# First context of the softmax attention loaded and split in the queries stage of a two-layer gated cross-attention block

## What was changed

The tiles of the raw and of the split context, with the semaphores of their load and split, are held over both stages. In the queries stage SyncE loads the context of batch 0, and GpSimd splits all of it behind its part of the normalisation. In the attention stage the load and the three splits of batch 0 are left out; batches 1 to 31 do as before.

```diff
+def load_context(sp, a, K, b):
+    v = a["ctxT"][bass.ds(b, 1), :, :].rearrange("b (k p) s -> p (b k) s", p=P)
+    sp.dma_start(K["a_rawT"][:, :, :], v).then_inc(K["a_ctx_in"], 16)
...
 def queries(nc, a, K):
...
+        @block.sync
+        def _(sp):
+            load_context(sp, a, K, 0)
+
         @block.gpsimd
         def _(pool):
             norm_pool(pool, n)
+
+            for g in range(KG):
+                cols = slice(g * GW, (g + 1) * GW)
+                pool.wait_ge(K["a_ctx_in"], 16)
+                pool.tensor_copy(K["a_ctxT"].hi[:, :, cols], K["a_rawT"][:, :, cols]).then_inc(K["a_c_hi"][g], 1)
+                pool.wait_ge(K["a_c_hi"][g], 1)
+                pool.tensor_tensor(K["a_ctxT"].lo[:, :, cols], K["a_rawT"][:, :, cols],
+                                   K["a_ctxT"].hi[:, :, cols].bitcast(F32), ALU.subtract).then_inc(K["a_c_lo"][g], 1)
...
 def softmax_attention(nc, a, K):
...
-        rawT = c.sb("a_rawT", [P, KC, S])
+        rawT, ctxT = K["a_rawT"], K["a_ctxT"]
...
-        ctxT = c.parts("a_ctxT", [P, KC, S])
...
-        ctx_in, q_in, q_masked = c.sem("a_ctx_in"), c.sem("a_q_in"), c.sem("a_q_masked")
-        c_hi, c_lo = each("c_hi", KG), each("c_lo", KG)
+        q_in, q_masked = c.sem("a_q_in"), c.sem("a_q_masked")
+        ctx_in, c_hi, c_lo = K["a_ctx_in"], K["a_c_hi"], K["a_c_lo"]
...
-                load(b + 1)
+                load_context(sp, a, K, b + 1)
...
             turn_queries(0)
-            load(0)
             load_codes(0)
             batch(0, first=True)
...
                     if w[0] == "C":
-                        split(of, int(w[1]))
+                        if not isinstance(of, int) or of:
+                            split(of, int(w[1]))
...
             K["qT"] = K["attT"]
+            held = Core(nc, until_attention)
+            K["a_rawT"], K["a_ctxT"] = held.sb("a_rawT", [P, KC, S]), held.parts("a_ctxT", [P, KC, S])
+            K["a_ctx_in"] = held.sem("a_ctx_in")
+            K["a_c_hi"], K["a_c_lo"] = ([held.sem(f"a_c_{m}{g}") for g in range(KG)] for m in ("hi", "lo"))
             queries(nc, a, K)
             softmax_attention(nc, a, K)
```

More of the change, by code:

```diff
@@ L1302, in _ @@
         def _(sp):
-            def load(b):
-                v = a["ctxT"][bass.ds(b, 1), :, :].rearrange("b (k p) s -> p (b k) s", p=P)
-                sp.dma_start(rawT[:, :, :], v).then_inc(ctx_in, 16)
             def turn_queries(b):
```

## The computation

```python
x = x + jnp.tanh(g_xattn[0]) * _L0_xattn_ref(_layernorm(x), ctx_2048, ...)   # linear attention
x = x + jnp.tanh(g_ffn[0]) * _L0_ffn_ref(_layernorm(x), ...)                 # 8 experts, top 2
x = x + jnp.tanh(g_xattn[1]) * _L1_xattn_ref(_layernorm(x), ctx_2048, ...)   # softmax attention
x = x + jnp.tanh(g_ffn[1]) * _L1_ffn_ref(_layernorm(x), ...)                 # 4-bit weights
return x                                             # x: (32, 56, 256), ctx_2048: (32, 1500, 256)

def _L1_xattn_ref(x, cond, wq, bq, wkv, bkv, wp, bp):   # 16 heads of 16
    q = _qdq(x) @ _qdq(wq).T + bq                       # _qdq: int8 fake quantisation of each row
    k, v = jnp.split(cond @ wkv.T + bkv, 2, axis=-1)
    attn = jax.nn.softmax(jnp.einsum('bnhd,bmhd->bhnm', q, k) * scale, axis=-1)
    o = jnp.einsum('bhnm,bmhd->bnhd', attn, v).reshape(B, N, C)
    return _qdq(o) @ _qdq(wp).T + bp
```

## Baseline

| | |
|---|---|
| median of 3 (range) | 3044.72 us (3043.29 to 3047.26) |
| profiled execution: time, span of the trace | 3053.78 us, 3052.1 us |
| busy share of the span: PE, PEld, DVE, ACT, POOL | 94%, 81%, 70%, 55%, 54% |
| first instruction of the queries stage, of the softmax attention | 1117.89 us, 1169.73 us |
| landing of `a_rawT` (32 loads of 1500 KB), median from issue | 6.2 us |
| landing of `a_q_now` (64 loads of 28 KB), median from issue | 1.9 us |

### Its profile

The page is one execution under the profiler, slowest core; times in us unless marked ns, Lnnn a source line. Parts: engine busy times, 40 slices in busy tenths (PEclk is TensorE's granted clock), DMA queues, the critical chain, the costliest instruction groups (busy, mean ns, idle before and its releaser), DMA issues. The chain is left out here.

```text
span 3052.1 us, 59607 instructions
## 1 busy us (share of the span) xinstructions
PE 2858.9 (94%) x20910; PEld 2462.7 (81%) x20910; DVE 2143.7 (70%) x3318; ACT 1692.9 (55%) x3055; POOL 1652.5 (54%) x1801
## 2 busy tenths in 40 slices
PE   5999999998879956999999999999999999997999
PEld 3999999998546634888888888888888888876998
DVE  4888888886412253777777777878777787775664
ACT  2666666664112213666666666666666666652443
POOL 3888888885221113556656566565555656532322
PEclk9999999999889987999999999999999999997999
DMA  4555455443711121101111011111101111004000
GB/s 137 150 150 147 143 148 152 141 146 83 224 47 46 45 57 46 60 30 59 50 39 58 30 59 34 54 53 35 59 29 59 50 39 59 29 14 166 7 7 13
DMA packets 110936, 225.23 MB, mean 74 GB/s; under 512 B 32800, under 2 KB 81040, under 8 KB 106864
## 3 DMA queue, kind: packets, MB, share of 16 engines
q1 hardware_dynamic: 105536, 215.86, 23.2%
q0 software_dynamic: 3216, 8.29, 0.8%
q10 hardware_dynamic: 2112, 0.12, 0.1%
HBM read 193.24 MB, written 27.33 MB: 72 GB/s over the span
## 5 line engine op out<-in xcount | busy, mean ns | idle before, releaser
L1562 DVE TENSOR_TENSOR a_probT<-a_p,a_probT 125x448 fp32r<-125x448 f32 x768 | 459.1, 617 | 155.0 <-ACT a_probT L1495 151.9
L1495 ACT CAST a_probT<-a_p 125x448 fp32r<-125x448 f32 x768 | 395.7, 537 | 255.8 <-PE a_p L1679 254.6
L1556 DVE TENSOR_REDUCE a_mxs<-a_s 112x1 f32<-112x1500 f32 x256 | 439.8, 1718 | 96.5 <-PE a_s L1667 93.0
L1694 PE MATMUL a_o<-a_probT,a_val 125*64 125x224 f32 x3072 | 473.2, 277 | 1.7 <-DVE a_probT L1562 0.9
L1679 PE MATMUL a_p<-ident,a_prob 112*125 112x112 f32 x3072 | 438.6, 274 | 2.5 <-DVE a_probT L1562 2.3
L1679 PEld LDWEIGHTS a_p<-ident,a_prob 112*125 112x125 f32 x3072 | 387.7, 188 | 43.7 <-issue 26.7
L1488 ACT ACTIVATE a_prob<-a_s,a_mxs 112x1500 f32<-112x1500 f32 x256 | 389.5, 1521 | 15.6 <-DVE a_mxs L1556 14.5
L1694 PEld LDWEIGHTS a_o<-a_probT,a_val 125*64 125x64 f32 x3072 | 337.8, 136 | 38.0 <-issue 24.5
L443 POOL TENSOR_TENSOR l_rows_lo<-l_raw,l_rows_hi 125x512 fp32r<-125x512 f32 x192 | 273.2, 1423 | 105.4 <-ACT l_rows_hi L478 105.4
L1412 POOL TENSOR_TENSOR a_two<-a_picked 64x224 f32<-64x224 f32 x128 | 84.1, 657 | 434.5 <-DVE a_picked L1574 434.5
L446 POOL TENSOR_TENSOR l_phik_lo<-l_phif,l_phik_hi 125x512 fp32r<-125x512 f32 x192 | 297.4, 1549 | 11.9 <-ACT l_phik_hi L484 11.9
(11 more groups left out here) (309 smaller groups left out, 7355.6 us busy)
## 6 DMA issues: line engine op xcount, KB each, us to landing
l_rawT<-in_ctxT SPq DMA_DIRECT2D x32, 1500.0 KB, 6.1
a_rawT<-in_ctxT SPq DMA_DIRECT2D x32, 1500.0 KB, 6.2
l_raw<-in_ctx SPq DMA_DIRECT2D x32, 1344.0 KB
e_wall<-in_L_ffn_w_gate_up SPq DMA_DIRECT2D x8, 1024.0 KB, 14.3
W_hi<-w_out_hi SPq DMA_DIRECT2D x32, 192.0 KB, 2.4
W_lo<-w_out_lo SPq DMA_DIRECT2D x32, 192.0 KB, 2.4
l_raw<-in_ctx SPq DMA_DIRECT2D x32, 156.0 KB
e_xb<-sorted_x SPq DMA_DIRECT2D x35, 129.0 KB, 2.0
```

The source lines that it names most:

```text
L1495: act.copy(p_target(j, f, 0), p_source(i)).then_inc(p_hi[i], 1)
L1556: dve.tensor_reduce(mxs[:, j:j + 1], s_bank[0:TT, :, 0:GW], AX.XY, ALU.max, negate=True).then_inc(max_done, 1)
L1562: dve.tensor_tensor(p_target(j, f, 1), p_source(i), p_target(j, f, 0).bitcast(F32), ALU.subtract).then_inc(p_read[i], 1)
L1694: mm = pe.matmul(o_bank[0:2 * PW, at:at + 2 * TT], flat(val[:, ch, j, :, :]), flat(probT[j % 2][:, ch, :, :]), start=(ch == 0), stop=(ch = ...
```

## On the chip

Change in run time: -0.27%.

| | before | after |
|---|---|---|
| median (range), 9 runs each | 3047.28 us (3043.04 to 3048.10) | 3037.51 us (3035.16 to 3040.26) |
| ratio after / before, 95% interval | | 0.9973 [0.9963, 0.9983] |
| profiled execution, span of its trace | 3052.1 us | 3037.3 us |

The change makes the kernel faster by 0.27%, some 8.2 us (0.0027 x 3047), with an interval of 5.2 to 11.3 us. The two traces differ by 14.8 us in span, but 8.0 us of that lie ahead of the queries stage (first instruction at 1117.89 before, 1109.85 after), in stages that the change does not touch. So the traces are compared from the start of the queries stage on.

What follows compares the result with a forecast made beforehand. Nothing was taken as throughput-bound at the attention head; load and split delayed the first scores. Taking them off that chain gained 17 us, with the barrier under 1 us and queries-stage splits free: 3028 us, from 3020 to 3037.

Steps and rivals of the forecast that it cites:

- TensorE stands idle for the first context: Head of the attention stage: nothing is bound by throughput, and first scores start only at 1197.28 after GpSimd's load wait and splits.
- the first scores would come 13 to 19 us sooner: Head of the attention stage: first scores start between 1178 and 1184.5 instead of 1197.28; 17 us taken.
- the gain is kept to the end: Behind the first scores TensorE is almost always busy, so their earlier start should last to the kernel's end.
- the added barrier: A barrier that the change adds, put at under 1 us.
- 24 key matmuls: Ahead of the first scores, from 1171.5: end at about 1183 at 1.2 GHz, or 1177 to 1178 at 2.4 GHz.
- the last key part: Ahead of the first scores: some 1.5 us added to the end of the key matmuls.
- GpSimd has nothing to do: Queries stage after 1127.6: about 10 us of splitting should end long before the stage, whose end other engines set.
- its sentence on what could go the other way: GpSimd's splits slow VectorE in the queries stage by 10 us, and batches cost more: about 3052 us; slower had chance 0.04.
- The other price in that sentence: Attention stage: earlier loads and moved tiles cost a few tenths of a microsecond in each of 31 batches.

## Looking back

### Why the prediction was wrong

**The main cause.** The forecast was a gain of some 17 us, and 8.2 were measured. The change is worth some 16.5 us at the head of the attention stage and gives back some 8 us in the queries stage. There GpSimd's six split operations (10.2 us) run beside the 16 tensor_scalars with which VectorE normalises `x`, and VectorE, which sets the length of that stage, takes 13.48 us for them instead of 5.26. With the same splits started only when VectorE had finished, the kernel took 3029.8 us, 16.8 under the kernel before (3045.6 in that series; the differences follow the ratio over all runs, not the medians); with the load and the splits added to the queries stage and nothing gained behind it, 3053.2, which is 7.3 over. The two add up to -9.5, and the whole change measured -8.2, with an interval from -11.3 to -5.2.

**What held.** The prediction said that TensorE stands idle for the first context, and that the first scores would come 13 to 19 us sooner, 17 as its best value: from the start of the attention stage to the first scores the traces show 27.55 us before and 11.11 after, 16.4 less. It said that the gain is kept to the end behind that; with the splits out of VectorE's way 16.8 us arrive at the end. It put the added barrier under 1 us; TensorE's wait ahead of its first matmul of the feed-forward, which lies behind that barrier, went from 3.35 us before to 3.71 after:

```profile
2750.00 1.93 PE L2008 MATMUL f_s<-ident,attT 128*112 128x128 f32 x8 [3.35 <-PEq L95]
```

```profile
2734.58 1.93 PE L2021 MATMUL f_s<-ident,attT 128*112 128x128 f32 x8 [3.71 <-PEq L95]
```

That 17 came so close to 16.4 is in part luck. The forecast let 24 key matmuls run through, at one clock or the other, and added 1.5 us for the last key part behind them. In the trace after they last 9.07 us, from 1171.20 to 1180.27, with a granted clock that is at neither level throughout (0.85 in the mean of that stretch); 1.54 us of that is a wait for VectorE's key part between the 12th and the 13th, and the first scores follow the last only 0.22 us later.

**The step that failed.** The forecast put the splits into the queries stage at no cost: "GpSimd has nothing to do" there, "so about 10 us of splitting should end long before that stage does, whose end VectorE, TensorE and ScalarE set". The splits do end long before, at 1129.72 of 1169.38. But an engine with nothing to do is not an engine whose work is free: it can stand in the way of the one that sets the pace. The price appears in the forecast only in its sentence on what could go the other way, as 10 us, and was left out of the sum; taken into it alone, it gives 3038, and 3037.5 were measured. With the 8.2 us that VectorE lost, the 17 become 9. The other price in that sentence, a few tenths of a microsecond in each of 31 batches, did not come: from the start of the first scores to that of the last the traces show 1532.8 us before and 1533.8 after.

**How the wait looks.** The 16 normalising operations after, in two windows (us, VectorE busy with their count, then clock and DMA): while GpSimd splits, and behind it.

```profile
1119.62:1129.72 10.10, 10.10 (x6) 0.50 0.00 0
1129.72:1133.13 3.41, 3.38 (x11) 0.50 0.00 0
```

One operation lies in both windows. So six VectorE operations meet the six of GpSimd, one each, and the other ten come behind them. Their durations (ns min/median/max, first and last start), and the sixth by itself:

```profile
L146 DVE TENSOR_SCALAR q_xn<-x,n_mv,n_rstd x6: 1097/1774/2451, 1119.6 to 1127.4; 112x256 f32<-112x256 f32 x6
L146 DVE TENSOR_SCALAR q_xn<-x,n_mv,n_rstd x10: 397/399/401, 1129.8 to 1132.7; 112x256 f32<-112x256 f32 x10
1127.42 2.45 DVE L146 TENSOR_SCALAR q_xn<-x,n_mv,n_rstd 112x256 f32<-112x256 f32 x1
```

The sixth ends at 1129.87, 0.15 us behind the end of the subtraction that it met (2.29 us from 1127.43). Its record is stretched over the wait, so VectorE looks busy: there is no idle time and no releaser in the profile, only a longer duration. Before, with GpSimd idle, the longest of the 16 took 0.413 us. GpSimd itself hardly lost: its casts went from 1.01 to at most 1.08 us.

The Trainium skill, in "SBUF — State Buffer", section "Who interferes with whom", says that VectorE and GpSimd share a pair of ports, that a tensor_scalar in the two-port mode and a GpSimd operation exclude each other for a whole instruction, and that a tensor_reduce never contends on trn2. That these 16 ran in the two-port mode no run here shows. For the rest the traces agree: a tensor_scalar took up to 2.451 us and ended with the GpSimd operation that it met, and with the splits moved behind the normalisation the reduce over 4096 elements took 4.42 us beside GpSimd's work, as without it, while the four tensor_scalars that met the rest of the splits took 5.63 us instead of 1.14. So it is not a share of bandwidth that every VectorE operation loses.

**It could have been read beforehand.** The kernel before has the same meeting in its setup stage, where GpSimd splits a weight (`T_Wk`) while VectorE normalises `x` for the first time. Timeline of the kernel before:

```profile
21.20 0.61 POOL L310 CAST T_Wk_hi<-raw_Wk 128x512 fp32r<-128x512 f32 x1
21.27 6.55 DVE L146 TENSOR_SCALAR s_xn<-x,n_mv,n_rstd 112x256 f32<-112x256 f32 x16 [3.11 <-POOL n_rstd L155]
21.89 1.26 POOL L312 TENSOR_TENSOR T_Wk_lo<-raw_Wk,T_Wk_hi 128x512 fp32r<-128x512 f32 x1
```

The same line, seen by its durations in the kernel before (ns min/median/max, first and last start):

```profile
L146 DVE TENSOR_SCALAR s_xn<-x,n_mv,n_rstd x16: 401/402/1421, 21.3 to 27.4; 112x256 f32<-112x256 f32 x16
...
L146 DVE TENSOR_SCALAR q_xn<-x,n_mv,n_rstd x16: 404/408/413, 1127.7 to 1132.5; 112x256 f32<-112x256 f32 x16
```

Beside 1.87 us of GpSimd work the 16 took 6.55 us instead of 5.26, a loss of 1.3 us, or 0.7 of GpSimd's time, and one of them took 1.421 us with a median of 0.402. Scaled to 10.2 us of splits this gives an estimate of 7 us; the loss measured in the queries stage was 8.2.

**What the halves say.** With the load alone in the queries stage and the splits left in the attention, the kernel took 3036.2 us, 8.2 under the kernel before: as much as the whole change. Moving the splits too gains about as much again at the head of the attention and loses it in the queries stage, unless they start where VectorE has finished. Not tried: another form for the 16 operations, or the splits on ScalarE.

### What to carry to other kernels

Before work is put on an idle engine, ask which busy engine it will run beside and whether the two exclude each other there; for GpSimd, look for the same VectorE operation elsewhere in the trace beside GpSimd work, and compare its longest duration with its median. A stretched duration is a wait that no idle column shows. Work that is off the critical path belongs in the stretch where the engine that it would hold up has nothing left to do, here the projection behind the quantisation, where the same splits cost nothing that the runs show.

### What the runs showed of the hardware

- Beside six GpSimd operations of 1.0 to 2.3 us (10.2 us in all) only six of VectorE's 0.4 us tensor_scalars (SBUF to SBUF, fp32, two scalars a partition read from SBUF) got through, each stretched to 1.10 to 2.45 us; a tensor_reduce of 4096 fp32 elements beside three of them kept its 4.42 us.
- The load of 1500 KB beside VectorE's statistics cost them nothing: the 16 operations of L138 took 5.33 us with it and 5.32 without.
